# First layer's scan: 8 channels x 16 states per step instead of 128 channels x one state

## The diff under test

One step now holds 8 channels x 16 states on the 128 partitions, and 16 steps make a chunk as before. B and C have the same rows in every step of a chunk, and a DMA repeats them over the partitions once per chunk (f32, without the split in three). delta and delta*u differ from step to step: delta is spread from its 8 rows to 128 partitions by matmuls that use a strip of 32 rows, delta*u by such matmuls in 11 steps of 16, and in the other 5 by a DMA through DRAM. In those 5 steps GpSimd makes the product with B, too. The decay has two PSUM buffers. The products with C are summed over the states by matmuls with 32 output columns, four steps at a time into four strips of y. The copy of the last state moves from GpSimd to ScalarE; the copy of C and the splitting in three parts fall away.

```diff
-    PROD_BUFS = 4
+    PROD_BUFS = 7
     PE_TAPS = 4
+    SUB = 8
+    STRIP = 32
 
 
     normed = nc.dram_tensor("normed", [D, L], F32).ap()
-    bc_parts = nc.dram_tensor("bc_parts", [DIRS * 3 * C, T], BF16).ap()
+    bc_rows = nc.dram_tensor("bc_rows", [DIRS * C, T], F32).ap()
+    du_rows = nc.dram_tensor("du_rows", [2 * C, T], F32).ap()
...
-        split = sb("split", [C, 2, T], BF16)
-        hi_mid = sb("hi_mid", [C, 2, 2, T], BF16)
-        temp = sb("temp", [C, 2, BANK])
-        dbu = sb("dbu", [C, 3, T])
+        b_rep = sb("b_rep", [C, 2, T])
+        c_rep = sb("c_rep", [C, 2, T])
+        dbu = sb("dbu", [C, 2, T])
+        dbu_pool = sb("dbu_pool", [C, 3, T])
         hs = sb("hs", [C, 3, T])
-        cs = sb("cs", [C, 3, T])
         prod = sb("prod", [C, PROD_BUFS, T])
...
-            first = (group * 3 + part) * C + c % 2 * D + k // 2 * 2 * N
-            return bc_parts[first:first + 2 * N, :]
+            first = group * C + c % 2 * D + k // 2 * 2 * N + part * N
+            return bc_rows[first:first + N, :].rearrange("(a n) t -> a n t", a=1).to_broadcast([SUB, N, T])
...
-                        parts = (("hi", hi_mid[:, q % 2, 0, :]), ("mid", hi_mid[:, q % 2, 1, :]), ("lo", split[:, q % 2, :]))
-                        for p, (done, part) in enumerate(parts):
-                            sp.wait_ge(st[done], q + 1)
-                            sp.dma_start(bc_parts[(q * 3 + p) * C:(q * 3 + p + 1) * C, :], part)\
-                              .then_inc(stored[q % 2][p], 16)
-                    for done in stored[0] + stored[1]:
+                        sp.wait_ge(st["bc_kept"], q + 1)
+                        sp.dma_start(bc_rows[q * C:(q + 1) * C, :], hs[:, q % 2, :]).then_inc(stored[q % 2], 16)
...
+                    def keep_bc(q):
                         act.wait_ge(st["bc"], q + 1)
                         if q >= 2:
-                            act.wait_ge(stored[q % 2][0], 16 * (q // 2))
-                        act.activation(hi_mid[:, q % 2, 0, :], group_flat(q), ACT.Copy).then_inc(st["hi"], 1)
-
-                    def mid(q):
-                        act.wait_ge(st["rest"], q + 1)
-                        if q >= 2:
-                            act.wait_ge(stored[q % 2][1], 16 * (q // 2))
-                        act.activation(hi_mid[:, q % 2, 1, :], hs[:, q % 2, :], ACT.Copy).then_inc(st["mid"], 1)
+                            act.wait_ge(stored[q % 2], 16 * (q // 2))
+                        act.activation(hs[:, q % 2, :], group_flat(q), ACT.Copy).then_inc(st["bc_kept"], 1)
...
-            b_ps, c_ps = banks[:, 0:2, :], banks[:, 2:4, :]
-            y_ps, da_ps = banks[:, 4:6, :], banks[:, 6:8, :]
-            LAG = 4
-            KEEP_AT = 2
-            SOFT = 6
-            DT_AT = 4
+            da_ps, du_ps, y_ps = [banks[:, 0:2, :], banks[:, 2:4, :]], banks[:, 4:6, :], banks[:, 6:8, :]
+            bc_loaded = [st["bc_even"], st["bc_odd"]]
+            spread = [st["spread_0"], st["spread_1"], st["spread_2"]]
+            kept = [st["kept_even"], st["kept_odd"]]
+            S = G * N
+            QUAD = C // STRIP
+            ON_POOL = (2, 5, 8, 11, 14)
+            V_AT = (2, 5)
+            KEEP_AT = 4
+            SOFT_AT = 4
+            SUM_AT = 8
+            TIMES_AT = 9
+            AHEAD = 3
+            LAG = 6
...
+            def dbu_of(s):
+                return dbu_pool[:, (pool_until[s] - 1) % 3, :] if on_pool(s) else dbu[:, (dve_until[s] - 1) % 2, :]
...
-                            sp.wait_ge(st["c_ready"], N * (g - 1))
-                        for part in range(3):
-                            sp.dma_start(split[part * 2 * N:(part + 1) * 2 * N, g % 2, :], bc_rows_of(g, part))\
-                              .then_inc(loaded[g % 2], 16)
+                            sp.wait_ge(st["prod_done"], N * (g - 1))
+                        sp.dma_start(b_rep[:, g % 2, :], bc_rows_of(g, 0)).then_inc(bc_loaded[g % 2], 16)
+                        sp.dma_start(c_rep[:, g % 2, :], bc_rows_of(g, 1)).then_inc(bc_loaded[g % 2], 16)
+
+                        sp.wait_ge(st["du_done"], g + 1)
+                        if g >= 2:
+                            sp.wait_ge(st["dbu_pool_done"], len(ON_POOL) * (g - 1))
+                        sp.dma_start(du_rows[g % 2 * C:(g % 2 + 1) * C, :], du[:, g % 2, :])\
+                          .then_inc(kept[g % 2], 16)
+                        sp.wait_ge(kept[g % 2], 16 * (g // 2 + 1))
+                        for m, n in enumerate(ON_POOL):
+                            at = len(ON_POOL) * g + m
+                            if at >= 3:
+                                sp.wait_ge(st["scan_done"], pool_steps[at - 3] + 1)
+                            first = g % 2 * C + n % QUAD * STRIP + n // QUAD * SUB
+                            sp.dma_start(dbu_pool[:, at % 3, :],
+                                         du_rows[first:first + SUB, :].rearrange("i (a t) -> i a t", a=1)
+                                         .to_broadcast([SUB, N, T])).then_inc(spread[at % 3], 16)
...
+                    def strip_of(s):
+                        return slice(s % QUAD * STRIP, (s % QUAD + 1) * STRIP)
+
+                    def decay_rows(s, j):
+                        g, q = s // N, s % N // QUAD
+                        last = pe.matmul(da_ps[s % 2][:, j, :], sel[strip_of(s), q, :],
+                                         delta[strip_of(s), g % 2, half_of(j)], start=True, stop=True)
+                        if j == 1:
+                            last.then_inc(st["decay_ready"], 1)
+
+                    def du_of(s, j):
+                        g, q = s // N, s % N // QUAD
+                        last = pe.matmul(du_ps[:, j, :], sel[strip_of(s), q, :], du[strip_of(s), g % 2, half_of(j)],
+                                         start=True, stop=True)
+                        if j == 1:
+                            last.then_inc(st["du_ready"], 1)
+
+                    def delta_rows(g, j):
+                        pe.matmul(du_ps[:, j, :], dt_comb[:, pieces[g][0], :], src(g, j * BANK, BANK),
+                                  start=True, stop=True).then_inc(st["v_ready"], 1)
+
+                    def sum_y(quad):
+                        g, q = quad // QUAD, quad % QUAD
+                        pe.wait_ge(st["prod_done"], QUAD * (quad + 1))
+                        if q == 0 and g >= 1:
+                            pe.wait_ge(st["y_kept"], g)
                         for j in range(2):
-                            last = pe.matmul(c_ps[0:weights.shape[1], j, :], weights, src(g, j * BANK, BANK),
-                                             start=True, stop=True)
-                        last.then_inc(done, 1)
-
-                    def dt_rows(g):
-                        project(g, dt_comb[:, pieces[g][0], :], st["dt_ready"])
-
-                    def spread(out, g, row, done):
-                        for j in range(2):
-                            last = pe.matmul(out[:, j, :], select[:, row, :],
-                                             split[0:6 * N, g % 2, j * BANK:(j + 1) * BANK], start=True, stop=True)
-                        last.then_inc(done, 1)
-
-                    def spread_b(s):
-                        g, n = s // N, s % N
-                        if n == 0:
-                            pe.wait_ge(loaded[g % 2], 48 * (g // 2 + 1))
-                        if s >= 1:
-                            pe.wait_ge(st["dbu_done"], s)
-                        spread(b_ps, g, n, st["b_ready"])
-
-                    def prepare(s):
-
-                        g, n = s // N, s % N
-                        if s >= 1:
-                            pe.wait_ge(st["c_copied"], s)
-                        if n == DT_AT and g + 1 < G:
-                            dt_rows(g + 1)
-
-                    def spread_c(s):
-                        g, n = s // N, s % N
-                        if n == DT_AT and g + 1 < G:
-                            pe.wait_ge(st["dt_copied"], g + 2)
-                        spread(c_ps, g, N + n, st["c_ready"])
-
-                    def sum_y(s, j):
-                        g, n = s // N, s % N
-                        if j == 0:
-                            pe.wait_ge(st["prod_done"], s + 1)
-                            if n == 0 and g >= 1:
-                                pe.wait_ge(st["y_kept"], g)
-                        last = pe.matmul(y_ps[:, j, :], ident[:, :], prod[:, s % PROD_BUFS, j * BANK:(j + 1) * BANK],
-                                         start=(n == 0), stop=(n == N - 1))
-                        if j == 1:
-                            last.then_inc(st["y_done"], 1)
-
-                    dt_rows(0)
-                    pe.wait_ge(st["dt_copied"], 1)
-
-                    for s in range(G * N + LAG):
-
-                        after_c = s < G * N and (s - LAG) % N < N - 1
-                        if s < G * N:
-                            spread_b(s)
```

(228 more changed lines are left out.)

70 lines of the change are left out of this document (25 added, 45 removed).

## What the kernel has to compute

```python
def selective_scan(u, delta, A, Bs, Cs, Dp):
    ...
    def step(h, inp):
        u_t, d_t, B_t, C_t = inp
        dA = jnp.exp(d_t[..., None] * A)
        h = dA * h + (d_t * u_t)[..., None] * B_t[:, :, None, :]
        return (h, jnp.einsum('bkdn,bkn->bkd', h, C_t))
    _, ys = lax.scan(step, h0, (uT, dT, BT, CT))
    return jnp.moveaxis(ys, 0, -1) + Dp[None, :, :, None] * u
...
x_dbl = jnp.einsum('bkdl,kcd->bkcl', xs, x_proj_w)
dts, Bsx, Csx = jnp.split(x_dbl, [R, R + N], axis=2)
delta = jax.nn.softplus(jnp.einsum('bkrl,kdr->bkdl', dts, dt_w) + dt_b[None, :, :, None])
A = -jnp.exp(A_logs).reshape(K, DI, N)
out_y = selective_scan(xs, delta, A, Bsx, Csx, Ds.reshape(K, DI))
```

## The kernel as it stood

| | us |
|---|---|
| median of three timed runs | 14313.0 |
| span of the profiled execution | 14320.8 |
| TensorE busy | 11704.0 (82%) |
| VectorE busy | 9960.7 (70%) |
| ScalarE busy | 6480.7 (45%) |
| GpSimd busy | 6776.7 (47%) |

### One profiled run, no edit

One profiled execution on the slowest core, in us unless ns is written; L12 is line 12 of the kernel. 1 busy time (PEld: TensorE's weight loads), 2 busy tenths in 40 slices (PEclk: granted clock), 3 DMA queues, 4 the chain that ended last, 5 costly groups with the idle time before them and its releaser, 6 DMA issues. The chain is left out here.

```text
span 14320.8 us, 130188 instructions
## 1 busy us (share of the span) xinstructions
PE 11704.0 (82%) x42736; PEld 5151.3 (36%) x42972; DVE 9960.7 (70%) x8023; ACT 6480.7 (45%) x7404; POOL 6776.7 (47%) x5396
## 2 busy tenths in 40 slices
PE   7887887887887788787888788677979889797997
PEld 2222222222222222222222222224425253443997
DVE  6997996997997997998799799555425253442111
ACT  4665664665664665665566566552140413212000
POOL 3774772774773675675477477003517062350000
PEclk9999998999998999999999999888989989898998
DMA  0000001000000000000000000102213031221001
GB/s 28 4 3 15 4 3 34 4 4 15 4 4 25 12 4 5 13 4 23 15 4 3 15 4 3 35 23 76 63 43 93 17 90 32 76 61 37 2 2 48
DMA packets 154454, 340.10 MB, mean 24 GB/s; under 512 B 31568, under 2 KB 69424, under 8 KB 152376
## 3 DMA queue, kind: packets, MB, share of 16 engines
q1 hardware_dynamic: 98456, 180.17, 3.9%
q0 software_dynamic: 55296, 151.07, 3.5%
HBM read 250.26 MB, written 80.76 MB: 23 GB/s over the span
## 5 line engine op out<-in xcount | busy, mean ns | idle before, releaser
L822 POOL TENSOR_TENSOR s_prod<-s_hs,s_cs 128x1024 f32<-128x1024 f32 x2048 | 4828.4, 2358 | 4.9 <-issue 3.1
L668 PE MATMUL p_banks<-s_prod,s_ident 128*128 128x512 f32 x8192 | 4345.6, 615 | 588.8 <-ACT s_cs L725 559.2
L796 DVE TENSOR_TENSOR_SCAN s_hs<-p_banks,s_carry,s_dbu 128x1024 f32<-128x1024 f32 x1536 | 3607.3, 2349 | 109.1 <-ACT p_banks L739 9.5
L739 ACT ACTIVATE p_banks<-s_work,s_a_neg 128x1024 f32<-128x1024 f32 x2048 | 2289.3, 1118 | 2636.7 <-DVE s_hs L796 2633.7
L636 PE MATMUL p_banks<-s_split,s_select 96*128 96x512 bf16 x8192 | 2480.3, 385 | 694.9 <-DVE s_dbu L764 328.0
L764 DVE TENSOR_TENSOR s_dbu<-s_work,p_banks 128x1024 f32<-128x1024 f32 x2048 | 2452.9, 1198 | 101.3 <-PE p_banks L636 100.4
L1552 POOL DMA_INDIRECT s_corners<-corner_table,s_index x1152 | 1285.6, 1116 | 2521.7 <-POOLq L52 1271.4
L725 ACT ACTIVATE s_cs<-p_banks 128x1024 f32<-128x1024 f32 x2048 | 2061.8, 1007 | 189.1 <-PE p_banks L636 189.1
L668 PEld LDWEIGHTS p_banks<-s_prod,s_ident 128*128 128x128 f32 x8192 | 1407.0, 189 | 1877.9 <-ACT s_cs L725 1398.3
L636 PEld LDWEIGHTS p_banks<-s_split,s_select 96*128 96x128 bf16 x8192 | 655.8, 98 | 3463.4 <-DVE s_dbu L764 1780.9
L818 POOL COPY s_carry<-s_hs 128x1 f32<-128x1 f32 x2048 | 488.0, 238 | 2783.7 <-DVE s_hs L796 2783.7
(11 more groups left out here) (249 smaller groups left out, 10150.7 us busy)
## 6 DMA issues: line engine op xcount, KB each, us to landing
s_split<-bc_parts SPq DMA_DIRECT2D x384, 64.0 KB, 1.9
s_x<-x_after_layer SPq DMA_DIRECT2D x48, 512.0 KB, 5.9
s_corners<-corner_table,s_index POOLq DMA_INDIRECT x1152, 2.7
corner_table<-s_rows SPq DMA_DIRECT2D x8, 2178.0 KB
s_u<-x SPq DMA_DIRECT2D x32, 512.0 KB, 6.1
bc_parts<-s_hi_mid SPq DMA_DIRECT2D x64, 256.0 KB, 2.2
bc_parts<-s_split SPq DMA_DIRECT2D x32, 256.0 KB, 2.0
s_ut<-normed SPq DMA_DIRECT2D x8, 1024.0 KB, 7.8
```

What stands on the lines that cost most here:

```text
L668: last = pe.matmul(y_ps[:, j, :], ident[:, :], prod[:, s % PROD_BUFS, j * BANK:(j + 1) * BANK], start=(n == 0), stop=(n == N - 1))
L739: act.activation(flat(da_ps), delta[:, g % 2, :], ACT.Exp, scale=a_neg[:, k * N + n:k * N + n + 1]).then_inc(st["da_done"], 1)
L796: dve.tensor_tensor_scan(ordered(hs[:, s % 3, :], g), ordered(flat(da_ps), g), ordered(dbu[:, s % 3, :], g), 0.0 if first else carry[:, n: ...
L822: pool.tensor_tensor(prod[:, s % PROD_BUFS, :], hs[:, s % 3, :], cs[:, s % 3, :], ALU.mult)\
```

## Timing with the edit

The edit cost 11.4% of the run time.

The changed kernel takes 15947.44 us (median of four runs, 15945.85 to 15954.21) against 14312.62 us: ratio 1.1144, interval 1.1128 to 1.116. It is 1635 us slower, or 0.80 us in each of 2048 steps. Each experiment further down is a single run. The kernel before took 14311.5 us when it ran beside the first three of them and 14310.7 us beside the other three, so differences of hundreds of us are far outside its scatter.

A forecast was written before the change was run, and what follows sets the result against it. VectorE was taken to bound the kernel, with TensorE the other limit. 14.31 ms less 0.72 (VectorE products) and 0.05 (dropped split), plus 0.2 for stalls and matmuls, gave about 13.75 ms: 13750 us, range 13480 to 14200.

The forecast's parts named there:

- matmuls of 2.2 us: TensorE's spread of decay and delta*u per step: 2.2 us, with Exp 1.12 us and hand-offs just fitting behind VectorE's product and scan.
- The gain on VectorE: VectorE loses 5 of 16 products with B per chunk: 3.33 us a step, 0.35 less, 0.72 ms in all.
- GpSimd's fullness and the hand-offs: GpSimd at 51.9 us a chunk, nearly as full as VectorE, with three state buffers: stalls of 0.05 to 0.15 us a step.
- The 0.2 ms allowed for stalls and hand-offs: Allowance of 0.1 us a step, 0.2 ms, for GpSimd stalls, strip matmuls and Exp hand-offs, and narrow matmuls.
- the dropped split of B and C: Saving from no longer splitting B and C: 0.05 ms, a guess that no row carries.
- Overlap of strips: TensorE's decay and delta*u matmuls use different strips of rows and can overlap; no row showed it, the column case made it likely.
- The strongest way to the other side: Strips do not overlap: TensorE needs 67.8 us a chunk, 15.5 ms, up to 17 ms; slower had chance 0.15 overall.
- the 1.06 of the prediction: Cost of one f32 TensorE matmul of 512 columns: 4345.6/4096 = 1.06 us.
- the 4.24 that it had: TensorE's us per step if strips do not overlap, from 67.8 us a chunk.

## Looking back

### Why the prediction was wrong

**The main cause.** The change made the kernel slower, 14312.62 to 15947.44 us, because its new matmuls on strips of 32 rows let TensorE's granted clock fall from 1.00 to a mean of 0.66 of 2.4 GHz within the scan, and because a step had too little slack for it. The spread of delta and delta*u took 1.98 us before the Exp at the full clock, and 3.78 at 1.2 GHz. With the Exp of 1.09 us that is 3.07 or 4.87 us, and VectorE's product and scan cover 3.57, so that at the low clock VectorE waited. Three runs of the changed kernel show it by moving the clock. In 5 steps of 16 one strip works alone. With these lone strips widened to 128 rows by zero weights, which costs TensorE no time (40 such matmuls took 34.50 us, like 40 full ones), the clock rose to 0.78 and the time fell to 14953.99 us. With 128-row work added on top, whose result nobody uses, it rose to 0.86 and the time fell to 14594.74 us. With all strips widened the clock was 1.00 and the time 15592.07 us, although the two strips no longer overlapped. A fourth run left the clock low (0.59) and shortened the matmuls, and was faster still, as told below.

**The step that failed.** The prediction took the spread as "matmuls of 2.2 us" that just fit behind VectorE's product and scan. It got that from full matmuls at the full clock, said nothing of whether the clock would stay, and so put the cost of a lower clock at nothing. The runs showed 1.98 us for the spread at the full clock and 3.78 at the low one, and the clock was low for most of the scan (a mean of 0.66 of the two levels 1.00 and 0.50). The other terms held or were a little too dear, as told below.

**The gain on VectorE: right.** The prediction had 3.33 us a step from 16 scans, 11 products and two extras a chunk (16 steps), 0.35 less than before. With the strips done in a single bf16 pass, which makes them short at either clock, the kernel took 13593.49 us, 718 below the kernel before, so 0.35 us a step, with VectorE busy 257.29 of 260 us. With the strips in f32 the step is there too while the clock is full: in the run with the added 128-row work, 14 steps took 46.7 us in a stretch that stayed at 2.4 GHz, 3.33 us each.

**GpSimd's fullness and the hand-offs: too dear.** The 0.2 ms allowed for stalls and hand-offs was hardly needed in the bf16 run: 0.77 ms were forecast without the allowance (0.72, and 0.05 for the dropped split of B and C), and 0.718 measured. So the spreads by DMA cost nothing that matters either.

**Overlap of strips: right, and no help against the clock.** The strongest way to the other side was put as strips that do not overlap. They do: 80 matmuls on two strips in turn took 34.60 us, 40 on 128 rows 34.50. (The Trainium skill, "TensorEngine Tiling (Array Packing)", section "Key Properties", says that different tiles can run in parallel; this run agrees, with two strips, four strips and four groups of 32 columns alike.) A dense f32 matmul of 512 columns costs 34.50/40 = 0.86 us, not the 1.06 of the prediction, which had divided busy time that includes the tails. The slower side came by another way than the one that the prediction named. Its time for that way, 15.5 ms, was nearly met by the run with all strips widened (15592.07 us), but by luck. At 0.86 us a matmul its count comes to 3.44 us a step and not the 4.24 that it had, and the waiting of the Exp behind matmuls in a row made up the rest (ScalarE waited 165.5 of 260 us for them).

**What holds the clock.** In a program with TensorE alone, each phase entered at the full clock, one strip with no idle time fell to a mean of 0.52. Two strips without waits held 1.00, with waits of 1.1 us for ScalarE they fell to 0.52. 128 rows with such waits held 1.00, although TensorE was busy for only 39.53 of 61.50 us. Waits alone are thus not the cause, and neither is the strip form alone. What fell was one strip without pauses, two strips with pauses, and two strips alternating with one. The kernel has both, in 5 of 16 steps one strip alone and in the others two with waits. And it does not recover by itself: two strips without a pause stayed at 0.50 for 52 us after the clock had fallen, while the 128-row stretch after the single strip came back within its 28.67 us (such a stretch took 25.99 us when entered at the full clock). Within the kernel's scan, 387 of 407 rises of the clock came right behind 32-column matmuls, which use all 128 rows and run in groups of eight.

The Trainium skill, "TensorE: Matmul & The Clock Gate", section "What's actually happening", says that the gate follows how busy TensorE has been. By that alone the stream on one strip should have held the clock. It had no idle time at all and fell to a mean of 0.52 over 65.4 us, while 128 rows with pauses, busy for 39.53 of 61.50 us, held 1.00. The measurement decides: the rows in use mattered more here than the idle time.

**What stays open.** No run held the full clock through the whole scan with the f32 strips as they are. The best such run had 0.86 and was 284 us behind the kernel before. Its stretches at the full clock, with 3.35 us a step over 1322 steps against 3.68 before, speak for the change being faster if the clock held. By how much is open: over 16 steps in a row with a mean clock of 0.97 or more it was 3.62 us a step, that run also has the lone strips widened and the added matmuls, and no whole run shows it.

### What to carry to other kernels

Don't price a matmul on a strip of the rows at the full clock unasked: here one strip alone, and two strips with pauses, ran at half of it. Read the granted clock of the changed stretch, and keep in the sum the case that it halves. If TensorE's part of a step has no slack at 1.2 GHz, either shorten it (one pass in place of f32) or keep 128 rows at work, with zero weights where that costs no time. A calculation of busy time by matmul count does not show this, and a busy share of 86% does not either.

### What the runs showed of the hardware that was not expected

- Work on one strip of 32 rows without any idle time lowers the granted clock: 0.52 over 65.4 us.
- The clock depends on its past: two strips without a wait held 1.00 for 34.6 us when they began at 1.00, and stayed at 0.50 for 52 us when they began at 0.50.
- Zero weights hold the clock like others: 128 rows with weights that were zero in 96 of them kept 1.00, 40 matmuls in 34.50 us.
- Added work can save time: 1022.7 us of unused matmuls, 359 us less in all.
